# Constant matmuls in the head, two norms and the style as one scale and offset, W1's low halves on VectorE, short contractions padded, a new order

### Which function is being tuned?

```python
# L0: norm over features, norm over tokens, style by subject, 2 of 8 experts
h = (x - mu) * rsqrt(var + 1e-5) * ln_g + ln_b
h_norm = (h - h.mean(1)) * rsqrt(h.var(1) + 1e-8)
hyp = relu(subj_emb[subject_ids] @ hyp_w1 + hyp_b1) @ hyp_w2 + hyp_b2
sty = relu(hyp @ sty_w1 + sty_b1) @ sty_w2 + sty_b2
gamma, beta = split(sty, 2); gamma = softplus(gamma) + 1e-8
h = h_norm * gamma + beta
gates, idx = top_k(softmax(h @ router_w), 2)
hid = relu(h @ exp_w1 + exp_b1)                  # (N, 8, 512)
x = x + sum_e combine[:, e] * (hid @ exp_w2 + exp_b2)
# L1: first and second differences of A*x and B*x along both axes, x = max(x + df*dt, 0)
# L2: layer norm scaled and shifted by a timestep embedding, attention (16 heads of 8,
#     bias and mask), gelu feed-forward (128 -> 512 -> 128), both with residuals
# L3: down to 32 + gelu, one of 16 expert matrices (32x32) by domain_id, up to 128, residual, layer norm
```

### What does the change do?

- hyp_w2 and sty_w1 have nothing between them but a bias: TensorE multiplies them into `joined_w` (and `joined_b`) at run time, and the product of hyper2 is left out.
- The token norm's statistics are taken from the transposed tile in PSUM. ln_g, the token norm, gamma and beta become one `slope` and one `offset` per feature and batch, and `hs` and `hs_hi` are computed from PSUM in one step. `hT` and `hn` are gone.
- W1's low halves are computed by VectorE, not by GpSimd.
- `gateT`, `hd`, `wsel` and `h3` get 128 rows, zero or met by zero rows, and the products over 8, 32, 33 and 65 rows contract over 128.
- Forty matmuls on a constant tile, whose result nobody reads, stand in TensorE's list, 29 of them ahead of embed.
- embed's and hyper1's matrices have a transfer of their own (49 KB), and expert_w comes ahead of the experts' weights.
- The order of all four engines is new. TensorE's adapter parts, that were spread among the first expert matmuls, come ahead of them.

```diff
@@ ORDERS["pe"], its beginning @@
-        embed hyper1 hyper2 norm0.0 style1 style2 adapter.0 adapter.1 first.0.0.0 adapter.2 first.0.0.1 adapter.3 logits.0 first.0.1.0 norm0.1
-        first.0.1.1 second.0.0 norm0.2 first.0.2.0 first.0.2.1 gateT.0 second.0.1 first.0.3.0 first.0.3.1 bias2.0 second.0.2 first.0.4.0 first.0.4.1
+        warm.0 warm.1 warm.2 warm.3 warm.4 warm.5 warm.6 warm.7 warm.8 warm.9 warm.10 warm.11 warm.12 warm.13 warm.14 warm.15 warm.16 warm.17 warm.18
+        warm.19 warm.20 warm.21 warm.22 warm.23 warm.24 warm.25 warm.26 warm.27 warm.29 embed warm.28 warm.31 warm.30 warm.33 warm.32 warm.35 warm.34
+        joined hyper1 style1 norm0.0 style2 adapter.0 adapter.1 adapter.2 adapter.3 warm.37 warm.36 warm.39 warm.38 first.0.0.0 first.0.0.1
+        first.0.1.0 logits.0 norm0.1 first.0.1.1 second.0.0 norm0.2 gateT.0 first.0.2.0 first.0.2.1 second.0.1 bias2.0 first.0.3.0 first.0.3.1
...
@@ ORDERS["dve"], its beginning @@
-        ids angles.0 angles.1 ids2.0 ids2.1 embed stats0.0 hyper1 norm0.0 hyper2 style1 stats1.0 softplus1 norm1.0 softplus2 style.0 stats0.1 stats0.2
+        ids stats0.0 embed ids2.0 hyper1 norm0.0 style1 ids2.1 squares stats1.0 softplus1 split.0 softplus2 slope.0 style.0 low.0 stats0.1 stats0.2
+        split.1 split.2 adapter norm0.1 split.3 norm0.2 gates1.0 gates2.0 weigh.0.0 gateT.0 stats1.1 stats1.2 weigh.0.1 slope.1 split.4 style.1
...
@@ transfers @@
-            sync.dma_start(mats[:, 0:NSTYLE], x_in["style_mats"]).then_inc(s["in_style"], 16)
+            sync.dma_start(mats[0:SE, 0:SE + SH], x_in["style_mats"][0:SE, 0:SE + SH]).then_inc(s["in_style"], 16)
             sync.dma_start(x[:, group(0), :], x_in["x"][group(0)].rearrange("b s d -> s b d")).then_inc(s["in_x0"], 16)
+            sync.dma_start(mats[:, SE + SH:NSTYLE], x_in["style_mats"][:, SE + SH:NSTYLE]).then_inc(s["in_style2"], 16)
             sync.dma_start(mats[:, NSTYLE:NFIRST], x_in["first_mats"]).then_inc(s["in_mats"], 16)
+            sync.dma_start(expert_w[:, :, :], x_in["expert_w"]).then_inc(s["in_expert"], 16)
...
@@ GpSimd @@
-            def split(e):
-
-                pool.wait_ge(s["w1_hi"], e + 1)
-                pool.tensor_tensor(w_parts[:, 1, e, :], w_in[:, 0, e, :], w_parts[:, 0, e, :], ALU.subtract).then_inc(s["w1_lo"], 1)
+            def pads(k):
+
+                if k == 0:
+                    pool.memset(gateT[:, :, :], 0.0).then_inc(s["gate_pad"], 1)
+                else:
+                    pool.memset(hd[:, :, :], 0.0)
+                    pool.memset(wsel[:, :, :], 0.0).then_inc(s["tail_pad"], 1)
...
@@ VectorE @@
+            dve.memset(warmth[:, :], 1.0).then_inc(s["warmth"], 1)
...
-            def hyper2():
-                dve.wait_ge(s["hyp2"], 1)
-                dve.tensor_scalar(hyp2T[:, :], banks[HYPER][:, 2 * B:3 * B], col("hyp_b2"), None, ALU.add).then_inc(s["hyp2T"], 1)
...
             def stats1(t):
 
-                dve.wait_ge(s["hT"], t + 1)
-                moments(1, t, tiles(hT, t), 1e-8)
-
-            def norm1(t):
-                normed(1, t, hn, hT, "hn")
+                mine = batches(t)
+                at = group(t)
+                dve.wait_ge(s["xnT"], t + 1)
+                for b, tile in zip(mine, range(SIZES[t])):
+                    last = dve.bn_stats(st[:, b, :], tiles_of(TURNED[t], t)[:, tile, :])
+                chain(last)
+                for b in mine:
+                    last = dve.bn_aggr(mean_var[1][:, b, :], st[:, b, :])
+                chain(last)
+                dve.wait_ge(s["squares"], 1)
+                dve.tensor_scalar(var_eps[1][:, at], mean_var[1][:, at, 1], squares[:, 0:1], 1e-8, ALU.mult, ALU.add).then_inc(s["var1"], 1)
+
+            def coefficients(t):
+
+                at = group(t)
+                dve.wait_ge(s["rstd1"], t + 1)
+                dve.wait_ge(s["gam"], 1)
+                dve.scalar_tensor_tensor(slope[:, 0, at], rstd[1][:, at], col("ln_g"), gamT[:, at], ALU.mult, ALU.mult)
+                chain(dve.scalar_tensor_tensor(slope[:, 1, at], rstd[1][:, at], squares[:, 1:2], gamT[:, at], ALU.mult, ALU.mult))
+                for b in batches(t):
+                    last = dve.tensor_scalar(offset[:, b:b + 1], mean_var[1][:, b, 0:1], slope[:, 1, b:b + 1], betT[:, b:b + 1], ALU.mult, ALU.add)
+                last.then_inc(s["slope"], 1)
 
             def style(t):
 
-                dve.wait_ge(s["hn"], t + 1)
-                for b in batches(t):
-                    last = dve.tensor_scalar(hs_hi[:, b, :], hn[:, b, :], gamT[:, b:b + 1], betT[:, b:b + 1], ALU.mult, ALU.add)
-                last.then_inc(s["hs_hi"], 1)
...
+                dve.wait_ge(s["slope"], t + 1)
+                for tile, signal in ((hs_hi, "hs_hi"), (hs, "hs")):
+                    for k, b in enumerate(batches(t)):
+                        last = dve.tensor_scalar(tile[:, b, :], tiles_of(TURNED[t], t)[:, k, :], slope[:, 0, b:b + 1], offset[:, b:b + 1], ALU.mult, ALU.add)
+                    last.then_inc(s[signal], 1)
...
+            def split(e):
+
+                dve.wait_ge(s["w1_hi"], e + 1)
+                dve.tensor_tensor(w_parts[:, 1, e, :], w_in[:, 0, e, :], w_parts[:, 0, e, :], ALU.subtract).then_inc(s["w1_lo"], 1)
...
@@ ScalarE @@
-            def norm0(t):
-
-                act.wait_ge(s["xnT"], t + 1)
-                act.activation(hT[:, group(t), :], tiles_of(GRID[0], t, FIRST[t] * S), ACT.Identity, bias=col("ln_b"), scale=col("ln_g")).then_inc(s["hT"], 1)
+            def joined():
+
+                act.wait_ge(s["joined_mm"], 1)
+                act.activation(joined_w[:, :], banks[GATE_B2][:, 0:SH // 2], ACT.Copy)
+                act.activation(joined_b[:, :], banks[GATE_B2][0:SH // 2, SH:SH + 1], ACT.Identity, bias=col("sty_b1")[0:SH // 2]).then_inc(s["joined"], 1)
...
@@ TensorE @@
+            def warm(k):
+
+                pe.wait_ge(s["warmth"], 1)
+                pe.matmul(banks[HIDDEN[1]][:, 0:256], warmth[:, 0:128], warmth[:, 128:384], start=True, stop=True)
...
+            def joined():
+
+                pe.wait_ge(s["in_style2"], 16)
+                pe.wait_ge(s["in_cols"], 16)
+                pe.matmul(banks[GATE_B2][:, 0:SH // 2], mat("hyp_w2T"), mat("sty_w1"), start=True, stop=True)
+                pe.matmul(banks[GATE_B2][0:SH // 2, SH:SH + 1], mat("sty_w1"), col("hyp_b2"), start=True, stop=True).then_inc(s["joined_mm"], 1)
+
+            def style1():
                 pe.wait_ge(s["hyp1T"], 1)
...
+                pe.wait_ge(s["joined"], 1)
+                pe.matmul(banks[HYPER][0:SH // 2, 3 * B:4 * B], joined_w[:, :], hyp1T[:, :], start=True, stop=True).then_inc(s["sty1"], 1)
...
-                pe.matmul(banks[TAIL[b]][:, 0:S], h3[:, b, :], mat("upT", p=A + 1), start=True, stop=True).then_inc(s["up_mm"], 1)
...
+                pe.matmul(banks[TAIL[b]][:, 0:S], h3[:, b, :], mat("upT"), start=True, stop=True).then_inc(s["up_mm"], 1)
```

More of the change, by code:

```diff
@@ L83 @@
[L83 to L90, removed]
@@ L91 @@
-        down.0 ffn2.2 expert.0 down.1 ffn2.3 x3T.2 up.0 expert.1 x3T.3 down.2 up.1 expert.2 down.3 up.2 expert.3 up.3""",
-    "act": """
[L93 to L101, removed]
@@ new lines @@
+        warm.19 warm.20 warm.21 warm.22 warm.23 warm.24 warm.25 warm.26 warm.27 warm.29 embed warm.28 warm.31 warm.30 warm.33 warm.32 warm.35 warm.34
+        joined hyper1 style1 norm0.0 style2 adapter.0 adapter.1 adapter.2 adapter.3 warm.37 warm.36 warm.39 warm.38 first.0.0.0 first.0.0.1
+        first.0.1.0 logits.0 norm0.1 first.0.1.1 second.0.0 norm0.2 gateT.0 first.0.2.0 first.0.2.1 second.0.1 bias2.0 first.0.3.0 first.0.3.1
+        second.0.2 first.0.4.0 first.0.4.1 logits.1 second.0.3 first.0.5.0 first.0.5.1 second.0.4 first.0.6.0 first.0.6.1 second.0.5 first.0.7.0
@@ new lines @@
+        first.0.7.1 gateT.1 second.0.6 logits.2 bias2.1 first.1.0.0 second.0.7 first.1.1.0 first.1.2.0 gateT.2 l1a.0 second.1.0 second.1.1 bias2.2
+        l1b.0 l1c.0 l1d.0 first.1.3.0 first.1.4.0 second.1.2 ada second.1.3 cond_x.0 first.1.5.0 first.1.6.0 project.0.0 project.0.1 second.1.4
+        sel.0.0 vee.0 sel.0.1 second.1.5 first.1.7.0 scores.0 scores.1 first.2.0.0 first.2.1.0 scores.2 scores.3 second.1.6 second.1.7 first.2.2.0
+        first.2.3.0 scores.4 scores.5 l1a.1 second.2.0 second.2.1 l1b.1 first.2.4.0 probsT.0 l1c.1 l1d.1 second.2.2 second.2.3 scores.6 first.2.5.0
@@ new lines @@
+        first.2.6.0 cond_x.1 second.2.4 second.2.5 first.2.7.0 scores.7 project.1.0 project.1.1 second.2.6 second.2.7 probsT.1 vee.1 sel.1.0 l1a.2
+        sel.1.1 probsT.2 l1b.2 l1c.2 l1d.2 probsT.3 values.0 scores.8 scores.9 probsT.4 values.1 values.2 values.3 scores.10 cond_x.2 probsT.5 ctx.0
+        project.2.0 project.2.1 scores.11 probsT.6 sel.2.0 sel.2.1 cxT.0 probsT.7 vee.2 values.4 values.5 values.6 values.7 scores.12 scores.13
+        probsT.8 probsT.9 ctx.1 probsT.10 scores.14 cxT.1 probsT.11 scores.15 values.8 values.9 values.10 values.11 probsT.12 probsT.13 ctx.2 x2.0
@@ new lines @@
```

(51 more changed lines are left out.)

99 lines of the change are left out of this document (52 added, 47 removed).

### What did one profiled run look like?

One profiled execution on the slowest core, in us unless ns is written; L12 is line 12 of the kernel. 1 busy time (PEld: TensorE's weight loads), 2 busy tenths in 40 slices (PEclk: granted clock), 3 DMA queues, 4 the chain that ended last, 5 costly groups with the idle time before them and its releaser, 6 DMA issues.

```text
span 136.2 us, 3263 instructions; the slowest of 8 cores (132.3 to 136.2 us)
## 1 busy us (share of the span) xinstructions
PE 115.5 (85%) x1168; PEld 100.5 (74%) x1168; DVE 91.4 (67%) x309; ACT 78.2 (57%) x196; POOL 66.4 (49%) x80
## 2 busy tenths in 40 slices
PE   0023689999999999999999999999999959999930
PEld 0022657799999999998998899988777947997510
DVE  0086681655398699667465877989999995562782
ACT  4003686375446365945764497784699995534510
POOL 1005419437970026982998983394176771010140
PEclk9999999999999999999999999999999999999955
DMA  0599999989999200000000000000000000000002
GB/s 0 147 306 284 274 286 262 297 282 284 294 286 290 61 0 5 0 0 7 2 0 0 5 0 0 5 0 0 5 2 0 7 0 0 5 0 0 0 0 77
DMA packets 10063, 11.82 MB, mean 87 GB/s; under 512 B 1328, under 2 KB 6576, under 8 KB 9920
## 3 DMA queue, kind: packets, MB, share of 16 engines
q1 hardware_dynamic: 9904, 11.60, 30.0%
q10 hardware_dynamic: 144, 0.03, 0.1%
HBM read 11.36 MB, written 0.26 MB: 85 GB/s over the span
## 4 chain that ended last, share of the span: by engine, by line
PE 70%; DVE 12%; DMA 4%; issue 4%; POOL 3%; ACT 3%; DVEq 0%; POOLq 0%
PE bank L1006 20%; PE bank L989 6%; PE bank L993 6%; PE bank L990 5%; DMA ids<-in_ids 4%; PE bank L1160 3%; PE bank L1166 3%; DVE mx L702 3%; PE bank L1095 2%; PE bank L1105 2%; POOL w_in L407 2%; PE bank L884 2%; PE bank L1119 2%; PE bank L1184 2%; PE bank L938 1%
## 5 line engine op out<-in xcount | busy, mean ns | idle before, releaser
L808 ACT ACTIVATE hid<-bank,cols 128x128 f32<-128x128 f32 (+1 forms) x96 | 30.6, 410 | 17.7 <-PE bank L993 17.7
L1006 PE MATMUL bank<-w_in,hid 128*128 128x128 f32 x256 | 32.0, 278 | 0.0
L1006 PEld LDWEIGHTS bank<-w_in,hid 128*128 128x128 f32 x256 | 30.4, 193 | 0.5
L359 POOL TENSOR_TENSOR rstd<-var_eps,minus_half 128x1 f32<-128x1 f32 (+1 forms) x17 | 10.0, 590 | 38.7 <-DVE var_eps L512 38.7
L381 POOL TENSOR_TENSOR bias<-bias,mask_f 128x512 f32<-128x512 f32 x16 | 20.1, 1285 | 10.2 <-DVE mask_f L626 10.2
L993 PE MATMUL bank<-hs_lo,w_parts 128*128 128x128 bf16 (+1 forms) x96 | 21.1, 249 | 0.3 <-DVE hs_lo L551 0.3
L407 POOL TENSOR_TENSOR w_in<-w_in,mx 128x512 f32<-128x512 f32 x16 | 16.5, 1040 | 9.6 <-DVE mx L702 9.5
L990 PE MATMUL bank<-hs_hi,w_parts 128*128 128x128 bf16 (+1 forms) x96 | 21.1, 249 | 0.0
L989 PE MATMUL bank<-hs_hi,w_parts 128*128 128x128 bf16 (+1 forms) x96 | 21.1, 248 | 0.1
L610 DVE SCALAR_TENSOR_TENSOR x<-bank,gate,x 128x128 f32<-128x128 f32 x32 | 10.4, 346 | 7.2 <-PE bank L1006 6.5
L694 DVE SCALAR_TENSOR_TENSOR w_in<-bank,bias 128x512 f32<-128x512 f32 x16 | 10.7, 684 | 1.4 <-PE bank L1095 1.3
(11 more groups left out here) (196 smaller groups left out, 232.8 us busy)
## 6 DMA issues: line engine op xcount, KB each, us to landing
w_in<-in_w SPq DMA_DIRECT2D x8, 512.0 KB, 9.7
mats<-in_later_mats SPq DMA_DIRECT2D x1, 1488.0 KB, 13.0
rows<-in_rows SPq DMA_DIRECT2D x1, 512.0 KB, 9.6
mats<-in_style_mats SPq DMA_DIRECT2D x1, 320.0 KB, 6.7
x<-in_x SPq DMA_DIRECT2D x2, 128.0 KB, 7.8
out<-w_parts SPq DMA_DIRECT2D x4, 64.0 KB, 1.6
mats<-in_first_mats SPq DMA_DIRECT2D x1, 164.0 KB, 7.5
expert_w<-in_expert_w SPq DMA_DIRECT2D x1, 64.0 KB, 10.3
```

The lines of the kernel that those rows point to most:

```text
L359: pool.tensor_tensor(rstd[k][:, at], var_eps[k][:, at], minus_half[:, at], ALU.pow).then_inc(s[f"rstd{k}"], 1)
L808: last = act.activation(hid[:, m % HID_RING, at], banks[HIDDEN[m % 2]][:, at], ACT.Relu, bias=col("exp_b1", e * FC + PER_BANK[t] * p + c))
L1006: last = pe.matmul(tiles_of(Y, t, e % TOGETHER[t] * N[t])[:, b, :], hid[:, m % HID_RING, c0:c0 + S], w_in[:, 1, e, c * D:(c + 1) * D], sta ...
```

### What were the times without the change?

| | us |
|---|---|
| median of 3 runs | 137.81 (137.09 to 138.06) |
| the profiled execution | 138.0 |
| its span on the slowest core (4) | 136.2 |
| spans of the eight cores | 132.3 to 136.2 |
| TensorE busy, 1168 matmuls | 115.5 (85%) |
| VectorE busy | 91.4 (67%) |
| ScalarE busy | 78.2 (57%) |
| GpSimd busy | 66.4 (49%) |

### Faster or slower?

New time over old: 0.9335, so faster.

The kernel after takes 128.5 us (128.34 to 129.05), against 137.6 us for the kernel before on the same chip: a ratio of 0.9335 (95% interval 0.9294 to 0.9376), 9.1 us less. The forecast was 132.9 us with a range from 130.0 to 136.0. Of all runs told here one, of the kernel with two adapter parts put back, took 145.48 us with one die at a lower clock, and the ratios leave it out.

The account below looks back on a forecast made before the run. TensorE was taken as the bound from 18.3 to about 100 us; 1.9 + 2.0 + 1.9 - 0.8 + 0.3 = 5.3 us, cut to 4.9 us for the softmax chain and extra waits, gave 132.9 us, range 130.0 to 136.0.

Parts of the forecast that it names:

- Start of the expert products: Head, style chain: joined matrices and folded norms start the first expert matmul at 16.4 instead of 18.35, about 1.9 us.
- The rate: First expert matmuls: 24 run at 1.2 GHz, 2.5 us too much; forty constant matmuls bring back 2.0 us.
- As they may not hold through the gaps: Constant matmuls in the head: the reason given for taking 2.0 us of the 2.5 us.
- Adapter parts out of the busy stretch: First expert matmuls: two adapter parts of about 1.0 us each leave TensorE's busy stretch, 1.9 us gained.
- The late low half: First experts: VectorE now makes the low halves and the second comes late, a TensorE stall of 0.8 us.
- The way named as the strongest to the slower side: First group: VectorE holds TensorE up 8 x 0.8 us, clock not raised: 139.5 us; slower by over 1% 0.04.
- Padding: Kernel's end: rows change, not columns; 0.3 us gained, where the last product took 0.79 us against 0.48 before.
- A tenth of the gain lost in the attention: Around 100 to 112 us, softmax on VectorE and GpSimd: about a tenth lost there and in extra waits, 5.3 to 4.9.

### Why the prediction missed: it had a loss behind the head where there was a gain of 3.5 us, and the head's sum came out near by luck

The main cause of the 9.1 us is the new order of the work, together with W1's low halves on VectorE. With all new functions (joined matrices, one scale and offset, padding, transfers, constant matmuls) in the old order and the low halves on GpSimd, the kernel took 136.14 us, a ratio of 0.9853 against 0.9335: order and low halves give about 7.1 us of the 9.1. The start of the second expert's second-layer product, called expert 1 here, divides the span. Ahead of it lie 5.2 us by medians of the eight cores, and they hang on the order and the place of the low halves: it starts at 28.87 us before, at 29.20 with the functions alone and at 23.67 after. Behind it lie 3.5 us, 1.2 from the functions and 2.3 from the order. In the head, putting two of four adapter parts back among the wide expert products took the kernel from 128.5 to 132.54 us, and putting the low halves back on GpSimd took it to 133.16. By the ratios, each to the kernel before timed beside the run, that is 3.4 and 3.9 us lost. These losses overlap and don't add up, since in both the clock stays at 1.2 GHz until the first second-layer product, on all eight cores and on seven.

The forecast's terms for the part ahead of expert 1 come to 5.0 us (1.9 + 2.0 + 1.9 - 0.8), against 5.2 measured. For the rest it had 0.3 us from padding less 0.4 us in the attention, so 0.1 us lost, against 3.5 us gained. The step that failed is the second: the gain behind the head was put at nothing, as the new order there was given no term but a loss. That the first agrees is luck, as its terms were off in both directions.

Step by step:

- **Start of the expert products, 1.9 us forecast from joined matrices and one scale and offset.** It was 2.5 us on the slowest core of each kernel and 1.15 us on the median core (16.24 to 15.09). The functions didn't give it by themselves: with them in the old order, low halves on GpSimd, the median start was 16.38. The forecast credited functions with what needed the queues too. On the slowest core about 0.6 us more was to be had (an estimate: the first product starts 0.74 us behind the end of the styled input, against 0.15 us before), as TensorE was still at the adapter parts and the last four constant matmuls.
- **The rate, 2.0 us forecast from the forty constant matmuls.** The rate did double sooner, but the cause was mistaken. Without them the kernel takes 129.29 us, 0.7 us more by the ratios and within the intervals, and added alone to the kernel before they give nothing (ratio 1.0002). They bring 2.4 GHz at 4.0 us on the slowest core, and it is lost again near 10.9 us, in the sparse style chain. "As they may not hold through the gaps" was the right doubt, given the wrong weight.
- **Adapter parts out of the busy stretch, 1.9 us forecast.** Put back, they cost 3.4 to 4.0 us. Their own time was sized rightly (2 x 0.94 us); what failed is taking them as nothing but that time. With them between the wide products, products 0.21 us apart last 8.4 us from the first on all eight cores; in the kernel after and in the one without constant matmuls 1.5 to 6.0 us. So most of the rate's gain belonged to this term. The Trainium skill says of the clock in "TensorE: Matmul & The Clock Gate", section "What's actually happening", that the default is the throttled state and activity releases it. The traces agree in kind: the clock rose only after work, and fell again in sparse stretches. They also show it at 1.2 GHz through a stretch in which TensorE was called busy nearly all the time, with narrow products among wide ones (busy 3.58 us of the 4 from 16 us on and all of the 4 from 20 us on, on the slowest core with the parts put back). The narrow products are not the only thing that goes with it. Moved back, they left TensorE idle ahead of the wide ones for 0.9 to 2.1 us (at most 1.1 in the kernel after); and with the low halves on GpSimd, all adapter parts ahead and 2.1 to 3.0 us of idle time, the clock rose as late on seven cores of eight.
- **The late low half, 0.8 us lost by forecast.** The wait was 0.38 us on the slowest core. What was missed is that the shorter style chain needed the move: with the eight low halves back on GpSimd the kernel loses about 4 us, as the first one stands ahead of the softplus power, which the styled input waits for. In the kernel before, GpSimd idled 0.8 to 2.6 us behind that low half, so it was no direct cost there. The way named as the strongest to the slower side, a wait of 0.8 us at each expert, did not come; VectorE was 74% busy. Its terms as given also add up to 140.1 us, not to the 139.5 that were forecast for it.
- **Padding, 0.3 us forecast at the end.** It is worth 0.95 us, nearly all ahead of the feed-forward: with 8 rows again the gate bias products make their steps 0.3, 0.2 and 0.4 us longer. "Padding changes rows, not columns" was true of each product and not of how it joins its neighbours. The rows that the 0.3 us came from were misread. In the kernel before, the last product took 0.79 us against 0.48 because the granted clock had fallen in between, as the timeline and windows of TensorE on the slowest core show:

```profile
129.15 0.48 PE L1184 MATMUL bank<-mats,h 33*128 33x128 f32 x2
...
130.41 0.79 PE L1184 MATMUL bank<-mats,h 33*128 33x128 f32 x2 [0.45 <-ACT h L868]
```

```profile
129.00:129.90 0.90, 0.79 (x5) 1.00 0.00 0
130.00:131.20 1.20, 0.79 (x2) 0.50 0.00 0
```

- **A tenth of the gain lost in the attention, put at 0.4 us (a tenth of 5.3 is 0.5).** This is the step that failed outright, with the wrong sign. From expert 1's second-layer product to the end the kernel went from 105.47 to 101.99 us. The functions with padding account for 1.2 of these 3.5 us (104.26 in the old order), the new order for 2.3, seen where the last scores turn into values (8.57 us before, 5.60 after). The order of the tail has no part in it: put back alone, it left these 101.99 us as they were. The chain of waits had shown VectorE and GpSimd there; the forecast read that as a fixed limit, while a table load of 1.28 us and its place in ScalarE's queue stood beside it. The Trainium skill gives about 1283 ns for such a load in "ScalarE: Activation LUTs", section "What ACT_TABLE_LOAD costs", and the trace agrees (1.28 us). How much of the 2.3 us is the load's place and how much the new order of the softmax stays open.

### What carries over to other kernels?

Try narrow products (few rows, few columns) ahead of a stretch of wide ones, where the engine would wait, and not among them: here two of them at 0.94 us each cost about twice that, as the clock rose later. Work that warms TensorE was worth little here, as a sparse stretch followed before the real work. Before a short dependency chain uses an engine, look what its queue holds just ahead: low halves of 1.15 us each on GpSimd, the first ahead of the softplus power, moved the whole kernel by 4 us. And when a change reorders all engines, price the late part of the kernel too, not only the head.

### What did the runs show of the hardware that was not expected?

- The granted clock on the page is no witness of a late first rise. In the kernel before it reads 1.00 from the start, while 256-column products on the slowest core start 0.21 us apart until 27 us; only the spacing shows 1.2 GHz. In the kernel after it reads 1.00 from 2 to 4 us, with constant matmuls 0.21 us apart. Once the clock has fallen again, the page reads 0.50.
- Products over 8 rows take 0.64 us to the next product where 128 rows take 0.45 us, though their weight loads are no longer (184 and 192 ns). The Trainium skill ("TensorE: Matmul & The Clock Gate", section "Step-by-step: what each phase is for") has the load's timing hang on the columns and not on the rows. The load agrees with that; the slot does not.
- GpSimd's work goes with longer operations on VectorE. The first normalisation of two tiles takes 0.60 us on six cores of the kernel before, and 1.48 and 1.51 us on the two on which a GpSimd subtraction of 1.15 us runs inside it. In the kernel after, the first conversion of 12 numbers takes 1.34 us beside a 1.81 us fill and ends 0.02 us behind it; before, without a fill beside it, it took 0.17 us. The timeline of the slowest core after:

```profile
4.72 1.81 POOL L360 MEMSET chooser<- 128x2048 bf16 x1
...
5.21 1.34 DVE L438 CAST idf<-ids 128x12 f32<-128x12 int32 x1 [3.94 <-DMA ids<-in_ids]
```

  The Trainium skill, "SBUF — State Buffer", section "SBUF: two separate sides", places contention among the engines at the port that GpSimd and VectorE share; these rows fit it. That the fills cost the head anything wasn't tried.
- The new order has a wait of its own, for a transfer. On one core of the kernel after (1.1 us more behind expert 1 than the others), the split of the feed-forward bias stands in VectorE's queue ahead of low halves and waits for the row transfers. VectorE's waits, then TensorE's timeline:

```profile
DVE ff_tanh L769 <- DMA dt_row<-in_dt: 1.2, 1, 1.2
```

```profile
36.56 0.28 PE L1043 MATMUL bank<-hs_hi,w_parts 128*128 128x256 bf16 x1 [0.91 <-DVE w_parts L637]
```

  The kernels without constant matmuls and with the old tail show such a core too (1.7 and 1.5 us). Since the slowest core sets the time, one such core among eight is enough to cost most of it.
- Which trait of the adapter products goes with the low clock (16 rows, 32 output partitions or 4 columns) was not separated, nor was the idle time that moving them back leaves.
